# Four networks in one kernel: the order of the first pair's work, unread products before the tail, and output parts of 144 columns

## What was changed

The first pair's steps are put in another order on all four compute engines. The row sums on GpSimd (`combine_rows` and `A0.xb`) go behind the eight `nrm` steps of the pair. The load of the identity goes from the sync queue to the head of ScalarE's queue; VectorE prepares scaled columns after the first normalisation; ScalarE runs one unread exp ahead of its waits. TensorE's unread products before the first transposes become 13 instead of 9, start after one memset instead of all, and read another tile. Unread products are added at steps 55 and 57 to 60 of the recurrence, before `C11.flip.x7`, and at the first step of the tail. The 16 output parts of 128 columns become 16 of 144, whose middle 32 columns are computed twice.

```diff
@@ -41,8 +41,8 @@
 
 
 TENSOR_ORDER = """
-H0.flip.x G0.flip.cn H0.k H0.q J0.k A0.score.0 H0.v K0.k K0.v A0.score.1 J0.v G0.fold A0.turn.1 A0.turn.0 A0.turn.3
-H1.flip.x A0.turn.2 A0.turn.4 A0.mix.0 H1.k A0.turn.7 A0.turn.6 A0.turn.5 A0.mix.1 H1.v A0.out.0 A0.out.1 C0.join
+H0.flip.x H0.k H0.q G0.flip.cn A0.score.0 J0.k H0.v K0.k A0.score.1 K0.v H1.flip.x J0.v G0.fold A0.turn.0 A0.turn.1
+A0.turn.2 A0.turn.3 A0.turn.4 A0.mix.0 A0.turn.5 A0.turn.6 A0.turn.7 H1.k A0.mix.1 H1.v A0.out.0 A0.out.1 C0.join
 H1.q A0.flip.x2 H2.flip.x A1.score.1 A0.ffn1.2 A0.ffn1.0 A0.ffn1.3 A0.ffn1.1 A1.turn.4 A1.turn.7 A1.score.0
 A1.turn.5 A1.turn.6 A0.ffn2 A1.turn.0 A1.turn.1 A1.mix.1 A1.turn.2 A1.turn.3 H2.k A1.mix.0 M0.flip.x3 H2.v
 M0.score.a A1.out.0 A1.out.1 H2.q M0.turn.a G1.flip.cn H3.flip.x M0.mix.a A1.flip.x2 A2.score.0 A1.ffn1.3 M0.cross
@@ -106,10 +106,10 @@
 """
 
 VECTOR_ORDER = """
-H0.stat.x G0.stat.c G0.bias H0.norm.x G0.norm.c H0.flip.x H1.stat.x H1.norm.x A0.max.0 A0.max.1 H0.v A0.max.2
-A0.max.3 A0.rec.0 A0.rec.1 A0.max.4 A0.max.5 A0.rec.3 J0.v G0.fold A0.turn.1 A0.rec.2 A0.max.7 A0.turn.0 A0.rec.4
-A0.max.6 A0.turn.3 A0.turn.2 A0.rec.7 H1.flip.x A0.rec.6 A0.turn.4 A0.mix.0 A0.rec.5 A0.turn.7 A0.turn.6 A0.turn.5
-A0.mix.1 H1.v G1.bias A0.out.0 A0.out.1 A0.stat.x2 G2.bias H2.stat.x C0.join A0.norm.x2 H2.norm.x A0.flip.x2
+H0.stat.x G0.stat.c H0.norm.x H0.flip.x G0.norm.c G0.bias H1.stat.x H1.norm.x A0.max.0 A0.max.1 A0.max.2
+A0.max.3 H0.v A0.rec.0 A0.rec.1 A0.max.4 A0.max.5 A0.rec.2 H1.flip.x A0.rec.3 J0.v G0.fold A0.turn.0 A0.max.6
+A0.rec.4 A0.turn.1 A0.max.7 A0.turn.2 A0.rec.5 A0.turn.3 A0.rec.6 A0.turn.4 A0.mix.0 A0.rec.7 A0.turn.5 A0.turn.6
+A0.turn.7 A0.mix.1 H1.v G1.bias A0.out.0 A0.out.1 A0.stat.x2 G2.bias H2.stat.x C0.join A0.norm.x2 H2.norm.x A0.flip.x2
 H2.flip.x A1.max.7 A1.max.4 A0.ffn1.2 A1.rec.7 A1.max.5 A0.ffn1.0 A1.rec.4 A1.max.6 A0.ffn1.3 A1.rec.5 A0.ffn1.1
 A1.rec.6 A1.turn.7 A1.turn.4 A1.max.0 A1.max.1 A1.max.2 A1.rec.0 A1.turn.5 A1.max.3 A1.rec.1 A1.turn.6 A1.rec.2
 A1.rec.3 A0.ffn2 A1.turn.0 A1.turn.1 M0.stat.x3 A1.mix.1 A1.turn.3 A1.turn.2 M0.norm.x3 G3.bias A1.mix.0 M0.flip.x3
@@ -198,7 +198,7 @@
 """
 
 SCALAR_ORDER = """
-G0.flip.cn H0.k H0.q J0.k A0.exp.0 K0.k A0.exp.1 A0.exp.3 A0.exp.2 K0.v A0.exp.4 A0.exp.7 A0.exp.6 A0.exp.5 H1.k
+H0.k H0.q G0.flip.cn A0.exp.0 J0.k A0.exp.1 K0.k A0.exp.2 A0.exp.3 K0.v A0.exp.4 A0.exp.5 A0.exp.6 A0.exp.7 H1.k
 H1.q A1.exp.7 A1.exp.4 A1.exp.5 A1.exp.6 A1.exp.0 A1.exp.1 A1.exp.2 A1.exp.3 H2.k M0.exp.a H2.q G1.flip.cn M0.mix.a
 A2.exp.0 M0.cross A2.exp.3 A2.exp.2 A2.exp.1 H3.k A2.exp.4 A2.exp.5 A2.exp.7 M0.exp.s A2.exp.6 B0.flip.x4 B0.q
 B0.exp.2 B0.exp.3 M1.exp.a B0.exp.1 B0.exp.0 H3.q G2.flip.cn B0.exp.5 J1.k B0.exp.4 B0.exp.6 B0.exp.7 M1.mix.a
@@ -236,8 +236,8 @@
 """
 
 GPSIMD_ORDER = """
-J5.zero H0.rstd.x G0.rstd.c G0.fold H1.rstd.x A0.xb A0.nrm.1 A0.nrm.0 A0.nrm.3 A0.nrm.2 A0.nrm.4 A0.nrm.7 A0.nrm.6
-A0.nrm.5 A0.rstd.x2 H2.rstd.x A0.x2b A1.nrm.7 A1.nrm.4 A1.nrm.5 A1.nrm.6 A1.nrm.0 A1.nrm.1 A1.nrm.2 A1.nrm.3 A1.xb
+J5.zero H0.rstd.x G0.rstd.c G0.fold H1.rstd.x A0.nrm.0 A0.nrm.1 A0.nrm.2 A0.nrm.3 A0.nrm.4 A0.nrm.5 A0.nrm.6
+A0.nrm.7 A0.xb A0.rstd.x2 H2.rstd.x A0.x2b A1.nrm.7 A1.nrm.4 A1.nrm.5 A1.nrm.6 A1.nrm.0 A1.nrm.1 A1.nrm.2 A1.nrm.3 A1.xb
 M0.rstd.x3 M0.x3b G1.rstd.c M0.nrm.a H3.rstd.x A1.rstd.x2 A1.x2b A2.nrm.0 M0.rstd.cr A2.nrm.3 M0.skip A2.nrm.1
 A2.nrm.2 M0.crg A2.nrm.5 A2.nrm.7 A2.nrm.4 A2.nrm.6 M0.nrm.s A2.xb M1.rstd.x3 M1.x3b G2.rstd.c B0.nrm.3 M1.nrm.a
 A2.rstd.x2 H4.rstd.x B0.nrm.1 B0.nrm.2 B0.nrm.0 A2.x2b B0.nrm.5 B0.nrm.4 B0.nrm.6 B0.nrm.7 A3.nrm.0 A3.nrm.3
@@ -360,14 +360,16 @@
 
 
 FIRST, SECOND, THIRD, FOURTH = 64, 32, 24, 8
-FIRST_PARTS = [(n, b, lo) for n in range(NT) for b, lo in ([(b, lo) for b in range(PAIR) for lo in (0, P)] if n < FULL else [(None, 0)])]
+PIECE = 144
+FIRST_PARTS = [(n, b, lo) for n in range(NT) for b, lo in ([(b, lo) for b in range(PAIR) for lo in (0, D - PIECE)] if n < FULL else [(None, 0)])]
 SIDE = 4
 CUTS = (0, FIRST, FIRST + SECOND, FIRST + SECOND + THIRD, P)
 FIRST_FROM, SECOND_FROM, THIRD_FROM = 67, 99, 122
 
 OCCUPIED_TEXT = """
-H0.flip.x.2 H0.k.2 C6.mix.2 B7.q.3 C7.q.3 B8.flip.x5.3 B9.turn.3.4 S0.step.21.2 S0.step.22.2 S0.step.41.2
-S0.step.47.2 S0.step.48.2 S0.step.50.2 S0.step.52.2 S0.step.56.2 S0.step.57.2 S0.step.58.2 S0.step.60.2
+H0.k.2 C6.mix.2 B7.q.3 C7.q.3 B8.flip.x5.3 B9.turn.3.4 S0.step.21.2 S0.step.22.2 S0.step.41.2
+S0.step.47.2 S0.step.48.2 S0.step.50.2 S0.step.52.2 S0.step.56.2 S0.step.57.3 S0.step.58.3 S0.step.60.3 S0.step.55.1
+S0.step.59.1 C11.flip.x7.1
 """
 OCCUPIED = {(s, i, step[:-1]): step[-1] for s, i, step in parse(OCCUPIED_TEXT)}
 
@@ -619,7 +621,7 @@
                     .then_inc(mask_loaded, 16)
 
             load_x(0)
-            for d, src in COLS_LOADS:
+            for d, src in COLS_LOADS[1:]:
                 sp.dma_start(d, src).then_inc(cols_loaded, 16)
             for w, d in (("k", wk), ("v", wv), ("q", wq)):
                 sp.dma_start(d["L0"][:], a[f"L0_w{w}"]).then_inc(qkv_loaded[w], 16)
@@ -836,8 +838,9 @@
                         mm = nc.tensor.matmul(dst, values, pT, start=(e != 1), stop=(e != 0))
                 mm.then_inc(filled, 1)
 
+            pe.wait_ge(set_up, 1)
+            occupy(w_bank[0], 13, by=a_half)
             pe.wait_ge(set_up, 4)
-            occupy(w_bank[0], 9, by=vpad["B"][:].rearrange("p b h n -> p (b h n)"))
             pe.wait_ge(cols_loaded, 16 * len(COLS_LOADS))
 
             def need(what):
@@ -883,7 +886,7 @@
                 d = w_bank[n % (W_BANKS - 1)]
                 if n < FULL:
                     at = of * D + lo
-                    mm = nc.tensor.matmul(d[0:FIRST, at:at + P], stT[0][:, PAIR * n + of, :], w_last[:, lo:lo + P],
+                    mm = nc.tensor.matmul(d[0:FIRST, at:at + PIECE], stT[0][:, PAIR * n + of, :], w_last[:, lo:lo + PIECE],
                                           start=True, stop=True)
                 else:
                     mm = nc.tensor.matmul(d[:, 0:D], stT[0][:, PAIR * n:PAIR * n + PAIR, :], w_last[:], start=True, stop=True)
@@ -935,6 +938,7 @@
                 n = t - EARLY
                 if n <= 4:
                     if n == 1:
+                        occupy(w_bank[W_BANKS - 1][HALF:P], 2)
                         for at in emptied_last([("C", j, ("drive",)) for j in range(UNITS)]):
                             ready(*at)
                         ready(exped, max(EXPED["C", j, ("exp", q)] for j in range(UNITS) for q in range(4)))
@@ -1101,9 +1105,9 @@
 
         @block.gpsimd
         def _(pool):
-            nc.gpsimd.memset(half[:], -0.5).then_inc(set_up, 1)
+            nc.gpsimd.memset(a_half[:], 0.0).then_inc(set_up, 1)
+            nc.gpsimd.memset(half[:], -0.5)
             nc.gpsimd.memset(zero[:], 0.0)
-            nc.gpsimd.memset(a_half[:], 0.0)
             nc.gpsimd.memset(w_drive[:], 0.0)
             nc.gpsimd.memset(mean_w[:], 1.0 / P)
             nc.gpsimd.memset(h4[:], 1.0).then_inc(set_up, 1)
@@ -1135,7 +1139,7 @@
             for s, i, step in program("g"):
                 kind, key = step[0], step[1] if len(step) > 1 else None
                 of = slice(blocks(s, i)[0], blocks(s, i)[-1] + 1)
-                if kind in JOBS and (i, kind) == (0, "xb"):
+                if (s, i, step) == ("A", 0, ("nrm", 0)):
                     combine_rows()
                 if kind == "rstd":
                     pool.wait_ge(stated, STATED[s, i, ("stat", key)])
@@ -1144,6 +1148,7 @@
                     add(to[:, of], veps[:, n, of], half[:, of], ALU.pow).then_inc(rstd_ready, 1)
                 elif kind == "fold":
                     pool.wait_ge(gate_loaded, 16 * len(GATE_LOADS))
+                    pool.wait_ge(set_up_dve, 1)
                     at = COLS["L1_n1w"]
                     add(wg[:, :, D:D + 4], fc1[:], cols[:, at:at + DC].unsqueeze(2).broadcast_to([P, DC, 4]), ALU.mult)\
                         .then_inc(scaled, 1)
@@ -1271,7 +1276,7 @@
                                             ALU.mult).then_inc(normed, 1)
 
             for n, (s, i, step) in enumerate(program("d")):
-                if n == 1:
+                if (s, i, step) == ("H", 0, ("flip", "x")):
                     prepare()
                 kind, key = step[0], step[1] if len(step) > 1 else None
                 of = slice(blocks(s, i)[0], blocks(s, i)[-1] + 1)
@@ -1482,14 +1487,16 @@
 
         @block.scalar
         def _(act):
+            nc.scalar.dma_start(*COLS_LOADS[0]).then_inc(cols_loaded, 16)
             nc.scalar.dma_start(c_in[:], a["ctx"][0:PAIR].rearrange("b s d -> s b d")).then_inc(c_loaded, 16)
             nc.scalar.dma_start(bias[:, 0], a["mask"][0:PAIR].rearrange("b q k -> q b k")).then_inc(mask_loaded, 16)
             nc.scalar.dma_start(cT[:, 0].rearrange("p c (b t) -> p (c b) t", b=PAIR), a["ctxT"][0]).then_inc(ct_loaded[0], 16)
             for d, src in GATE_LOADS:
                 nc.scalar.dma_start(d, src).then_inc(gate_loaded, 16)
```

(3 more changed lines are left out.)

## The program it belongs to

```python
tgt1 = layer_norm(x, g1, be1)
x = x + self_attn(tgt1, mask, ...) + (ctx @ Wg.T + bg)
x = x + relu(layer_norm(x, g2, be2) @ W1.T + b1) @ W2.T + b2
...
U = (xn @ W_in.T + b_in) @ Bmat
def step(s, u_t):
    s = silu(s @ A.T) + u_t
    return (s, s)
_, states = scan(step, zeros((16, 64)), U.transpose(1, 0, 2))
ssm_out = einsum('tbs,sh->bth', states, Cmat)
x = residual + ssm_out
return x + (program_probs.mean(axis=1) @ W_prog.T + b_prog)[:, None, :]
```

## Where the time went without the edit

| | us |
|---|---|
| median of 3 runs | 795.85 (795.36 to 796.44) |
| the profiled execution's own time | 796.07 |
| its span in the profile | 794.3 |
| TensorE matmul busy | 762.3 (96%) |
| VectorE busy | 574.8 (72%) |
| ScalarE busy | 446.1 (56%) |
| GpSimd busy | 348.8 (44%) |
| granted TensorE clock, mean | 0.957 of full |

### One profiled run, no edit

The page is one execution under the profiler, slowest core; times in us unless marked ns, Lnnn a source line. Parts: engine busy times, 40 slices in busy tenths (PEclk is TensorE's granted clock), DMA queues, the critical chain, the costliest instruction groups (busy, mean ns, idle before and its releaser), DMA issues.

```text
span 794.3 us, 18678 instructions
## 1 busy us (share of the span) xinstructions
PE 762.3 (96%) x6484; PEld 622.0 (78%) x6484; DVE 574.8 (72%) x2457; ACT 446.1 (56%) x1812; POOL 348.8 (44%) x393
## 2 busy tenths in 40 slices
PE   7899999998999998999999999999999889999998
PEld 6788788886788887888888888788878768885555
DVE  4778979867977789778877896887597786773111
ACT  3734838756845793558285565555575855552111
POOL 3625455644633555625454436454464362430000
PEclk9999999999999999999999999999999999996555
DMA  9920000000000000000000000000000000002102
GB/s 339 323 61 7 15 9 14 2 21 2 15 15 1 7 15 15 0 9 2 28 0 2 11 19 1 1 1 2 2 2 2 1 3 1 2 2 49 48 11 53
DMA packets 17639, 22.15 MB, mean 28 GB/s; under 512 B 4101, under 2 KB 14218, under 8 KB 16906
## 3 DMA queue, kind: packets, MB, share of 16 engines
q1 hardware_dynamic: 15968, 19.52, 7.8%
q10 hardware_dynamic: 1578, 1.45, 0.6%
HBM read 17.82 MB, written 2.10 MB: 25 GB/s over the span
## 4 chain that ended last, share of the span: by engine, by line
PE 71%; DVE 17%; issue 5%; ACT 4%; POOL 2%; DMA 1%; DVEq 0%; SPq 0%; POOLq 0%
PE work_bank L744 20%; PE work_bank L753 17%; PE work_bank L1025 7%; PE work_bank L736 3%; PE work_bank L836 3%; DVE xn L1269 3%; PE scores_bank L928 3%; DVE stats L1294 2%; DVE probsT L1365 2%; PE scores_bank L796 2%; DVE probs L1252 2%; ACT probs L1517 2%; PE work_bank L1017 2%; PE work_bank L926 1%; PE scores_bank L904 1%
## 5 line engine op out<-in xcount | busy, mean ns | idle before, releaser
L1114 POOL TENSOR_TENSOR probs<-probs,rtotal 128x512 f32<-128x512 f32 (+1 forms) x176 | 167.8, 966 | 141.0 <-DVE rtotal L1354 139.0
L1517 ACT ACTIVATE probs<-probs,nmx 128x128 f32<-128x128 f32 x448 | 173.5, 391 | 56.8 <-DVE nmx L1252 56.3
L1365 DVE COPY probsT<-work_bank 128x512 f32<-128x512 f32 (+1 forms) x176 | 107.8, 632 | 12.5 <-PE work_bank L1025 11.9
L753 PE MATMUL work_bank<-L_w,hidden 128*128 128x256 f32 x512 | 115.8, 381 | 0.3 <-ACT hidden L1574 0.3
L1114 POOL TENSOR_TENSOR rstd<-veps,half 128x2 f32<-128x2 f32 (+1 forms) x68 | 44.7, 657 | 151.0 <-DVE veps L1302 150.0
L753 PEld LDWEIGHTS work_bank<-L_w,hidden 128*128 128x128 f32 x512 | 95.3, 190 | 13.3 <-issue 0.5
L1025 PE MATMUL work_bank<-ident,probs 128*128 128x128 f32 x640 | 93.9, 277 | 7.5 <-POOL probs L1114 3.5
L1025 PEld LDWEIGHTS work_bank<-ident,probs 128*128 128x128 f32 x640 | 72.7, 142 | 21.2 <-POOL probs L1114 11.8
L1517 ACT ACTIVATION_READ_ACCUMULATOR probs<-probs,nmx 128x1 f32 x448 | 85.0, 190 | 0.0
L1252 DVE CUSTOM_DVE_ANT_0 probs<-scores_bank,bias 128x128 f32<-128x128 f32 x256 | 57.3, 284 | 10.2 <-PE scores_bank L796 9.8
L744 PE MATMUL work_bank<-B_actT,L_w 128*128 128x128 f32 (+1 forms) x384 | 63.7, 314 | 1.0 <-DVE B_actT L1326 0.9
(11 more groups left out here) (241 smaller groups left out, 1594.2 us busy)
## 6 DMA issues: line engine op xcount, KB each, us to landing
L_w<-in_L_w SPq DMA_DIRECT2D x4, 1024.0 KB, 14.8
x_all<-in_x SPq DMA_DIRECT2D x8, 256.0 KB, 3.6
cT<-in_ctxT SPq DMA_DIRECT2D x7, 256.0 KB, 2.7
c_in<-in_ctx SPq DMA_DIRECT2D x7, 256.0 KB, 2.7
rows<-in_rows SPq DMA_DIRECT2D x1, 1280.0 KB, 9.6
out<-x_all SPq DMA_DIRECT2D x8, 128.0 KB
bias<-in_mask SPq DMA_DIRECT2D x7, 128.0 KB, 2.1
L_wk<-in_L_wk SPq DMA_DIRECT2D x2, 256.0 KB, 6.5
```

The source lines that it names most:

```text
L753: mm = nc.tensor.matmul(d[:, b * D:b * D + D], xT, w, start=(n == 0), stop=(n == len(todo) - 1))
L1114: return nc.gpsimd.tensor_tensor(out, a0, a1, op)
L1365: nc.vector.tensor_copy(turn_slot(s, i, key)[:, 0:n], d[:, 0:n * P].rearrange("p (j k) -> p j k", j=n))\
L1517: ins = nc.scalar.activation(e_at[slot][:, j, :], src, ACT.Exp, bias=nmx[:, slot, j:j + 1], scale=1.0 if s == "C" else -1.0, accum_out=tot ...
```

## Forecast, written ahead of the run

The prediction took TensorE to bound most of the span, its clock at half in the tail. It summed 795.85 - 2.5 (start) - 9 (tail) = 784 us, rounded up to 785 for late loads, range 774 to 795 us.

## Timing with the edit

New time over old: 0.972, so faster.

| | before | after |
|---|---|---|
| median of 3 runs, us | 795.85 (795.36 to 796.44) | 774.05 (771.91 to 774.72) |
| ratio | | 0.972, 95% interval 0.9688 to 0.9751 |
| the profiled execution's own time, us | 796.07 | 774.72 |
| its span, us | 794.3 | 772.9 |
| TensorE matmul busy, us | 762.3 | 743.7 |

The change gained 21.8 us, where 11 were forecast.

A forecast was written before the change was run, and what follows sets the result against it.

The forecast's parts named there:

- the lull at the tail's entry: At about 722.3 us, TensorE busy 0.55 of 1 us as its clock falls to half; added unread products fill it.
- 9 in the tail: Tail's gain in the sum: 35 x 0.29 = 10 us, less as the 144 columns dilute it.
- how long the clock holds: In the tail, full clock through the first 35 or so steps; it may fall again among later, sparser parts.
- a case beside the sum: In the tail, a clock held to the end, some 63 steps, would give 18 us; no chance of its own given.
- the number 35: Count of first tail steps through which the clock was taken to hold, each 0.29 us less.
- What a step gives: In the tail, silu to silu 0.94 us at half clock, about 0.65 us possible at full clock, 0.29 us less.
- The start: First pair's path about 2.5 us earlier, with first normalisation ahead of scaled columns; 2.5 us of gain.
- The late loads: At the start, row sums moved behind the scalings delay loads that wait for them; up to 1 us cost.
- The wide parts: In the tail, if the clock falls at once, 16 wider parts cost about 0.9 us and the gain is nil.

## Looking back

### Why the prediction was wrong

The main cause of the gain is TensorE's clock in the tail, the last 67 steps of the recurrence, in which TensorE's product and ScalarE's silu take turns. From its 1st silu to its 57th the tail of the kernel after took 34.3 us at full clock, and that of the kernel before 55.9 us, all but the first of it at half clock. From silu's table load to the end it took 51.8 us (721.11 to 772.9) against 73.5 us (720.82 to 794.3): 21.7 us less, which is all of the 21.4 us by which the spans differ, since the entry came 0.3 us later. The direction and the mechanism were forecast: the unread products (products whose result nobody reads) fill the lull at the tail's entry and the clock then holds. That the clock is the cause, and not the products as such, is shown by the kernel before itself: in the one execution of 33 in which its mean clock was 0.993 it took 771.45 us.

The size was not forecast: 11 us, of which 9 in the tail and 2.5 at the start less rounding, against 21.8 us. The step that failed is how long the clock holds. The forecast took some 35 steps of 0.29 us, 10 us, and kept 18 us for a clock that held to the end, as a case beside the sum.

- **How long the clock holds.** The clock was full for 57 of the 67 steps of the tail, and fell when 10 were left; in a second profiled execution of the same kernel it fell when 2 were left. I expected the sparse stretches of one product between two steps to drop it again; they did not, neither with 144 nor with 128 columns, until 2 to 10 steps were left in each of the ten profiled executions, over all kernels, that ran at the full clock behind the entry. No row stood behind the number 35. The 22 further steps alone, at the forecast's 0.29 us, are 6.4 us.
- **What a step gives.** I took 0.65 us as the full-clock step from the half-clock latencies (0.18 us of silu and 0.43 us around the product). Measured, silu to silu is 0.61 us with a part of 144 columns between, and 0.55 us with an unread product, since the product's own part of the loop shrinks with the clock too (0.43 us to the silu after it at half clock, 0.32 us at full). Over the 50 intervals that hold neither of the long products below, the gain is 17.1 us, 0.34 us each and not 0.29.
- **The long products.** I left out the four intervals between silus with a full-width part in them, which went from 1.47 to 0.85 us each, and the two with an input product of 512 columns, 1.92 to 0.97 us. Together they give 2.5 + 1.9 = 4.4 us; with the 17.1 us of the others this is the 21.5 us by which the 56 intervals differ.
- **The start.** 2.5 us were forecast. TensorE's first transposes did come 2.45 us earlier and the first scores 3.4 us. From there the lead shrank: the last of ScalarE's 32 exps started 2.7 us earlier (34.03 us before, 31.37 after), pair 0's output product 1.5 us and its feed-forward 1.2 us; ahead of the last the clock was at half from about 46.9 to 50.3 us, behind a run of one-column products. The same work was still 1.2 us earlier at 700 us, and the table load 0.3 us later, behind the unread products at steps 55 to 60: in this pair of traces they make TensorE and with it the recurrence 1.5 us later. By time, the kernel with the start's changes alone took 793.86 us (nine of ten executions with the fall) against 796.27 us before, 2.4 us less; the tail's changes alone, without the start, took 774.98 us against 774.05 us with both, in another set of executions. So the start is worth 1 to 2.4 us. One trace of each can't say it closer: two executions of the kernel after reached the table load at 721.11 and 723.23 us.
- **The late loads.** I charged up to 1 us for row sums moved behind the scalings. In the change only the last of these sums moved. With all of them moved the kernel took 779.8 us, 6 us more: the mask of pair 1 then waits in the load queue, and VectorE 4.3 us for it. The risk was real, the change doesn't take it.
- **The wide parts.** I charged 0.9 us if the clock fell. That was about right: with the two unread products at the entry left out and the clock fallen, a step with a wide part took 0.99 us against 0.94 us before, some 0.8 us for 16. At full clock it takes 0.03 us more than with 128 columns, some 0.5 us; by time, the kernel with 128 columns took 771.9 and 773.06 us in two sets, and the kernel after 774.05 and, beside the second set, 773.18 us. In none of ten executions with 128 columns did the clock fall at the entry or among the parts.

The case kept beside the sum, 18 us in the tail and 2.5 at the start, comes out near the measured gain partly by luck: the steps it counted gave more than it said, and the start less in the trace.

The runs also showed what the forecast treated as a single event to be a matter of how often. By their times and mean clocks, the kernel before held its clock in the tail in one execution of 33, and through a part of it in another (771.45 and 786.29 us); the kernel with the start's changes alone in one of ten (770.92 us). With the two unread products at the entry and not those before it, 3 of 16 executions fell; with those before it and not the two, 3 of 4; with both, none of 35. So the two at the entry do most of it, and the others take away falls that these leave, as far as 3 of 16 against none of 35 shows it. There are two thin places: in the trace with the start's changes alone the clock fell at 718.5 us, where TensorE has only a step's product and two transposes between its waits, and without the two at the entry at 724.6 us, behind the table load of 1.28 us. That each set of products mends the place it stands at is likely but not shown, since the three falls with the entry's two alone have no trace. The 144 columns were not needed in any of the ten executions without them. The full-clock tail is not made faster by the products, only made far more frequent: the best executions with none of them (770.92 us) and with all (771.91 us in the kernel after) are alike.

Two things stay open: what drops the clock in the last steps, since parts of 144 columns there did not keep it to the end; and why a kernel whose work is the same each time falls in one execution and not in another.

### What to carry to other kernels

When TensorE reads as 100% busy in a stretch, look at its granted clock there before believing that the work is what bounds it; here the same 56 steps ran in 34 us or in 56. A few unread products in the thin places just ahead of a long sparse phase can be worth far more than their cost, but a place that decides by chance has to be judged by many executions, each with its clock: four without a fall looked like proof, and the next twelve, with the same two unread products at the entry, had three. And before work is moved back on one engine, follow what its semaphore releases: here a load queue stood behind it.

### What the runs showed of the hardware that I had not expected

- The granted clock fell from 1.00 to 0.50 with no gap in TensorE's work longer than about half a microsecond (the longest near it was 0.48 us, both in the kernel before and without the two products at the entry). In the microsecond of the fall TensorE was busy 0.55 before and 0.93 in the run with the start alone; in the five microseconds ahead of it, TensorE was busy 0.69 to 1.00 of each.
- Once at 0.50 it stayed there for 68 us (722.3 to about 790.6 us) in the kernel before, with TensorE recorded busy 67.00 of 67.00 us from 723 to 790, on products of 16 and 128 columns for the most part, with weight loads between them; much the same list at 1.00 stayed there for 34 us in the kernel after. It came back as the last recorded products, of 256 columns, ended, and read 1.00 while TensorE did nothing:

```profile
785.00:790.00 5.00, 5.00 (x22) 3.92 (x22) 1.31 (x4) 0.71 (x4) 0.00 (x0) 0.50 0.17 39
790.00:792.00 2.00, 0.62 (x2) 0.00 (x0) 0.92 (x2) 0.00 (x0) 0.00 (x0) 0.86 0.24 62
792.00:794.00 2.00, 0.00 (x0) 0.00 (x0) 0.00 (x0) 0.00 (x0) 0.00 (x0) 1.00 0.34 102
```

  In the kernel after it read 0.50 to the end, behind the same products. So in the tail the level on entry decided for tens of microseconds, more than the list of work did. The Trainium skill ("TensorE: Matmul & The Clock Gate", "What's actually happening") says that "the default state is throttled, and activity releases the throttle". These rows do not show such a default (the clock reads 1.00 in the first 20 us as well), and time recorded as busy did not release it.
- Behind a run of one-column products (29 of them in 1.83 us, from 43.88 us) the clock was at half from about 46.9 to 50.3 us in the kernel after. It stayed at 1.00 there in the kernel before, and in the run with parts of 128 columns, whose work up to that place is the same as that of the kernel after: here too it differs by execution. In the profiled executions it fell to half for a few microseconds at other places of the first 60 us as well (0.83 as the mean of 30 to 40 us in the second profile of the kernel after).
